# Six staging buffers, output turned on TensorE, queries' rotation in four passes, routing arithmetic in whole-array operations: one change to a two-layer attention and expert kernel

**Trace summary.** How to read it: one execution, slowest core, us unless ns; L and a number is a source line. 1 busy time by engine, 2 the same in 40 slices (tenths; PEclk the granted TensorE clock), 3 DMA queues, 4 the chain that set the end, 5 groups by cost and what they waited for, 6 DMA issues and landing times. The chain is left out here.

```text
span 2284.3 us, 43252 instructions
## 1 busy us (share of the span) xinstructions
PE 1939.4 (85%) x17023; PEld 1251.0 (55%) x17023; DVE 1771.9 (78%) x2708; ACT 1252.1 (55%) x1674; POOL 1056.5 (46%) x899
## 2 busy tenths in 40 slices
PE   4499999999998999999689999655888999988786
PEld 3267777777766777777555555332335455543332
DVE  6489999999999999999387776596875655567752
ACT  4577666666666666666234443410454555457575
POOL 2456666676666667664110000527770000028773
PEclk9799999999999999999899999875999999999897
DMA  4399999999999999999850000117207544722321
GB/s 129 103 166 174 170 172 162 171 165 168 165 167 163 169 163 168 167 168 169 170 207 0 0 0 0 64 66 189 67 14 160 137 122 119 159 86 86 90 80 53
DMA packets 750408, 282.69 MB, mean 124 GB/s; under 512 B 683234, under 2 KB 738582, under 8 KB 748554
## 3 DMA queue, kind: packets, MB, share of 16 engines
q1 hardware_dynamic: 737930, 254.89, 56.9%
q0 software_dynamic: 12288, 25.21, 3.8%
HBM read 82.64 MB, written 46.33 MB: 56 GB/s over the span
## 5 line engine op out<-in xcount | busy, mean ns | idle before, releaser
L711 DVE TENSOR_TENSOR a_rows<-a_probs,a_rows 128x1024 f16<-128x1024 f32 x272 | 526.1, 1973 | 6.3 <-ACT a_rows L758 5.7
L1629 DVE TENSOR_REDUCE s_pmax<-s_MX 128x1 f32<-128x512 f32 (+3 forms) x640 | 366.2, 607 | 183.9 <-PE s_MX L1400 90.5
L750 ACT ACTIVATE a_probs<-a_S,a_negmax 128x1024 f32<-128x1024 f32 (+7 forms) x384 | 316.8, 863 | 322.6 <-DVE a_negmax L696 167.7
L1549 ACT ACTIVATE s_PT<-s_ST 128x1024 f32<-128x1024 f32 (+3 forms) x320 | 278.5, 895 | 287.6 <-PE s_ST L1422 177.0
L628 PE MATMUL a_S<-k_part,acc 128*128 128x512 f16 (+3 forms) x1920 | 386.2, 349 | 11.6 <-POOLq L562 6.4
L647 PE MATMUL a_O<-v_part,x 128*128 128x129 f16 x4368 | 276.5, 225 | 41.7 <-DVE a_out L705 30.6
L647 PEld LDWEIGHTS a_O<-v_part,x 128*128 128x128 f16 x4368 | 265.4, 100 | 51.4 <-DVE a_out L705 37.9
L1400 PE MATMUL s_MX<-s_ks,s_qs 102*128 102x512 bf16 (+3 forms) x640 | 226.0, 374 | 74.9 <-DVE s_pmax L1629 52.8
L694 DVE TENSOR_REDUCE a_piecemax<-a_S 128x1 f32<-128x1024 f32 (+7 forms) x256 | 252.7, 987 | 42.2 <-PE a_S L628 31.4
L758 ACT CAST a_rows<-a_probs 128x1024 f16<-128x1024 f32 x272 | 271.9, 1048 | 19.5 <-DMA x<-a_rows 11.4
L628 PEld LDWEIGHTS a_S<-k_part,acc 128*128 128x128 f16 x1920 | 174.0, 98 | 160.8 <-ACT a_probs L750 7.6
(11 more groups left out here) (210 smaller groups left out, 3286.2 us busy)
## 6 DMA issues: line engine op xcount, KB each, us to landing
xe<-zeros SPq DMA_DIRECT2D x8, 1024.0 KB, 17.2
s_rows<-xe SPq DMA_DIRECT2D x32, 256.0 KB, 3.1
ye<-s_res SPq DMA_DIRECT2D x32, 256.0 KB, 2.2
s_qs<-qd SPq DMA_DIRECT2D x96, 64.0 KB
s_wgu<-in_gate SPq DMA_DIRECT2D x32, 192.0 KB, 3.2
s_wgu<-in_up SPq DMA_DIRECT2D x32, 192.0 KB, 3.9
s_wd<-in_down SPq DMA_DIRECT2D x32, 192.0 KB, 4.2
s_ks<-kd SPq DMA_DIRECT2D x18, 256.0 KB
```

The costliest lines, as they stand in the source:

```text
L711: v.tensor_tensor(rows[:, n % NR, HALF:], probs[:, n % NP, :], rows[:, n % NR, 0:HALF], ALU.subtract).then_inc(s["rows_low"], 1)
L750: ins = act.activation(probs[:, n % NP, here], S[USE["piece", n] % NS][:, here], ACT.Exp, bias=negmax[:, u % 4, e:e + 1])
L1549: act.activation(PT[:, u % 2, 2 * pr:2 * pr + 2, q0:CH], ST[pr][:, :, q0:CH], ACT.Exp).then_inc(s["exp_done"], 1)
L1629: ins = v.tensor_reduce(pmax[:, j % 2, hd, tt, r:r + 1], MX[n % 2][:, 0:w], AX.X, ALU.max)
```

**Starting point.**

| | before |
|---|---|
| time, median of 3 (lowest to highest) | 2288.22 us (2287.9 to 2290.24) |
| profiled execution: time, span | 2286.14 us, 2284.3 us |
| TensorE busy (matmul) | 1939.4 us, 85% |
| VectorE busy | 1771.9 us, 78% |
| ScalarE busy | 1252.1 us, 55% |
| GpSimd busy | 1056.5 us, 46% |
| mean granted TensorE clock | 0.934 of full speed |

**Computes.**

```python
# layer 0 attention: rotated queries and keys, causal softmax, shared k and v
q = (xn @ Wq).reshape(b, n, h, dh).transpose(0, 2, 1, 3)
k, v = (xn @ Wkv)[..., :dh], (xn @ Wkv)[..., dh:]
q = (q * cos + rotate_half(q) * sin) * dh ** -0.5
k = k * cos + rotate_half(k) * sin
attn = softmax(where(causal, -max, einsum('bhid,bjd->bhij', q, k)))
out = einsum('bhij,bjd->bhid', attn, v).transpose(0, 2, 1, 3).reshape(b, n, h * dh) @ Wo
# layer 0 network: W = LUT[4-bit code] * scale of its block of 32
inter = gelu_tanh(xt @ Wg.T) * (xt @ Wu.T); out = inter @ Wd.T
# layer 1 attention: q, k, v = x @ W + b; scores + slope * distance; softmax; @ Wo + bo
# layer 1 experts
topw, topi = top_k(softmax(xf @ router_weight), 8); topw = topw / topw.sum(-1)
order = argsort(topi.reshape(-1)); pos = arange(m * 8) - starts[se]   # place in its expert
valid = pos < CAP                                                      # CAP = 128
out = sum over valid choices of topw * (silu(x @ gate_e) * (x @ up_e)) @ down_e
# each sublayer: x = x + s * silu(f) on layer-normed x
```

**Change tried.** In `setup_phase` the staging buffers are six instead of two, x's turned copy is stored in two halves, and ScalarE's weight casts (`wide_high`) are placed two to each of the first three key/value steps, so none is left behind the last. In `attention0_phase` the buffers of probabilities `NP` go from 3 to 4 and those of rows `NR` from 5 to 4; the output is turned by f16 transposes on TensorE into the ring of three score buffers `S`, and copied out by ScalarE, instead of by a DMA transpose; GpSimd's rotation has four passes in four units instead of five in three, its two casts and the multiplication of scales being ScalarE's now; ScalarE waits for maxima once for each piece. In `project1_phase` the running sum over earlier tiles is one of four tiles at a time with more matmuls instead, the places of the choices are found by three whole-array operations in place of 16 rounds, the exponent of the router comes at the first projection step instead of the sixth, and values are made among the projections and copied by ScalarE, their bias being added in `layer1_stream` to the context.

```diff
 setup_phase
-        wide = sb("wide", [P, 2, KT, CH])
+        wide = sb("wide", [P, NW, KT, CH])          # NW = 6
...
-            sp.wait_ge(s["x_low"], NT // 2)
-            for part in range(2):
-                sp.dma_start(mem.xTd[part], xT[part][:]).then_inc(s["x_out"], 16)
-            for n in range(6, 8):
-                load_wide(n)
+            for half in range(2):
+                sp.wait_ge(s["x_low"], NT // 4 * (half + 1))
+                for part in range(2):
+                    now = slice(N // 2 * half, N // 2 * (half + 1))
+                    sp.dma_start(mem.xTd[part][:, :, now], xT[part][:, :, now]).then_inc(s["x_out"], 16)
...
                 elif e[0] == "k":
+                    if n < 3:
+                        wide_high(2 + 2 * n)
                     keys(n)
                 else:
                     values(n)
                     if n < 3:
-                        wide_high(2 + n)
-            for n in range(5, 8):
-                wide_high(n)
+                        wide_high(3 + 2 * n)
 attention0_phase
-        NS, NP, NR, NPT = 3, 3, 5, 6
+        NS, NP, NR, NPT = 3, 4, 4, 6
...
+        def split(k):
+            return [k - LAG - 1] if 0 <= k - LAG - 1 <= LAST else []
...
-        for u in range(len(UNITS)):
-            USES += [("piece", 2 * u), ("piece", 2 * u + 1)]
-            if u in ASK:
-                USES.append(("ask", ASK[u]))
+        for k in range(STEPS):
+            if k <= LAST:
+                USES += [("piece", 2 * k), ("piece", 2 * k + 1)]
+                if k in ASK:
+                    USES.append(("ask", ASK[k]))
+            USES += [("turn", u) for u in split(k)]
...
 gpsimd
                 if step == 0:
                     pool.wait_ge(s["rope_in"], TABLES[g])
                     pool.wait_ge(s["qraw_in"], m + 1)
-                    for x, y in ((straight, cos), (crossed, sin)):
-                        ...
+                    turn_by(straight, cos)
+                elif step == 1:
+                    turn_by(crossed, sin)
                     pool.sem_inc(s["rope_done"], 1)
-                elif step == 1:
+                elif step == 2:
                     if m >= 3:
                         pool.wait_ge(s["scores_done"], 2 * (first_unit(m - 3) + 4))
-                    own(pool.tensor_tensor(straight, straight, crossed, ALU.add))
-                    own(pool.tensor_copy(high, straight))
+                    pool.tensor_tensor(straight, straight, crossed, ALU.add).then_inc(s["q_summed"], 1)
                 else:
+                    pool.wait_ge(s["q_high"], m + 1)
                     own(pool.tensor_tensor(low, straight, high, ALU.subtract))
...
-                for step in range(3):
-                    if k - 2 - step in ASK:
-                        rotate(ASK[k - 2 - step], step)
-                if k - 1 in FIELDS:
-                    unpack(*FIELDS[k - 1])
+                for step in range(4):
+                    if k - 1 - step in ASK:
+                        rotate(ASK[k - 1 - step], step)
+                if k - 3 in FIELDS:
+                    scale_fields(*FIELDS[k - 3])
+                if k - 4 in FIELDS:
+                    weights_low(*FIELDS[k - 4])
 tensor
+            def turn_output(u):
+                w = 2 * len(sides(u))
+                n = USE["turn", u]
+                pe.wait_ge(s["o_split"], u + 1)
+                slot_free(pe, n)
+                for i in range(w):
+                    ins = pe.transpose(turned(n)[:, P * i:P * (i + 1)], orow[:, u % 2, DH * i:DH * (i + 1)], ident16[:])
+                ins.then_inc(s["o_turned"], 1)
...
                 for u in weighed(k):
                     weigh(u)
+                for u in split(k):
+                    turn_output(u)
 scalar
-                    act.wait_ge(s["negmax_ready"], MAXES[u, e])
+                act.wait_ge(s["negmax_ready"], max(MAXES[u, e] for e, k0, k1, c0 in segments(u, p)))
...
+            def take_turned(u):
+                w = 2 * len(sides(u)) * DH
+                act.wait_ge(s["o_turned"], u + 1)
+                if u >= 3:
+                    act.wait_ge(s["y_step"], u - 2)
+                act.copy(oT[:, u % 3].rearrange("p i n -> p (i n)")[:, 0:w], turned(USE["turn", u])[:, 0:w]).then_inc(s["ot_in"], 1)
...
             for k in range(STEPS + 1):
+                if k - 4 in ASK:
+                    queries_high(ASK[k - 4])
+                if k - 4 in FIELDS:
+                    weights_high(*FIELDS[k - 4])
+                if k in FIELDS and FIELDS[k][1] == 0:
+                    scale_block(FIELDS[k][0])
                 for g in finished(k - 1):
                     take_tiles(g)
+                for u in split(k - 1):
+                    take_turned(u)
 project1_phase
-                if n == 5:
+                for t in VALUES_AT(n):
+                    act.wait_ge(s["v_done"], t + 1)
+                    act.copy(mem.v1[:, t, :, 0:HD], VALUES[t % 2].rearrange("p (h d) -> p h d", d=HD)).then_inc(s["v_free"], 1)
+                if n == 0:
                     act.wait_ge(s["shifted"], 1)
                     act.activation(prob[:], prob[:], ACT.Exp).then_inc(s["exped"], 1)
...
-            own(v.tensor_copy(seen[:, 1, :], mask[:, 0, :]))
-            for t in range(2, NT):
-                own(v.tensor_tensor(seen[:, t, :], seen[:, t - 1, :], mask[:, t - 1, :], ALU.add))
+            own(v.tensor_reduce(fours[:], mask[:].rearrange("p (g a) e -> p g e a", a=TPC), AX.X, ALU.add))
+            own(v.tensor_copy(seen[:, 1, :], fours[:, 0, :]))
+            for g in range(2, NC):
+                own(v.tensor_tensor(seen[:, g, :], seen[:, g - 1, :], fours[:, g - 1, :], ALU.add))
...
-            own(v.tensor_copy(pos[:], LP[:]))
-            for t in range(NT):
-                own(v.tensor_tensor(hit[:], eid..., idxf[:, t, :]..., ALU.is_equal))
-                own(v.tensor_tensor(hit2[:], hit[:], pos[:, t, :]..., ALU.mult))
-                own(v.tensor_reduce(posk[:, t, :], hit2[:], AX.X, ALU.add))
-                v.wait_ge(s["v_done"], t + 1)
-                v.tensor_tensor(mem.v1[:, t, :, 0:HD], VALUES[t % 2]..., bv[:]..., ALU.add).then_inc(s["v_free"], 1)
+            own(v.tensor_tensor(hit[:], eids, idxf[:]..., ALU.is_equal))      # [P, NT, TOPK, E], bf16
+            own(v.tensor_scalar(pos[:], LP[:], float(CAP), None, ALU.min))
+            own(v.tensor_tensor(hit[:], hit[:], pos[:]..., ALU.mult))
+            own(v.tensor_reduce(posk[:], hit[:], AX.X, ALU.add))
```

More of the change, by code:

```diff
@@ L91, in setup_phase @@
         sem = lambda n: ctx.enter_context(nc.semaphore("s0_" + n))
+        NW = 6
         xn = sb("xn0", [P, NT, D])
@@ L109, in setup_phase @@
         VP = [ps(f"VP{i}", [P, CH]) for i in range(2)]
-        names = ("x_in0 x_in1 const_in rope_in wide_in0 wide_in1 wide_scaled wide_high wide_free x_out pool dve rstd_ready both_ready stat_ready "
+        names = ("x_in0 x_in1 const_in rope_in wide_scaled wide_high wide_free x_out pool dve rstd_ready both_ready stat_ready "
                  "xn_ready xg_ready turned high g_low x_low k_done k_free k_turned k_high v_done v_high v_out")
-        s = {n: sem(n) for n in names.split()}
+        s = {n: sem(n) for n in [f"wide_in{i}" for i in range(NW)] + names.split()}
         block = ctx.enter_context(nc.Block())
@@ L140, in load_wide @@
             def load_wide(n):
-                if n >= 2:
-                    sp.wait_ge(s["wide_free"], n - 1)
+                arrived = s[f"wide_in{n % NW}"]
+                if n >= NW:
+                    sp.wait_ge(s["wide_free"], n - NW + 1)
                 if n < 4:
                     for q in range(4):
-                        sp.dma_start(wide[:, n % 2, :, P * q:P * (q + 1)],
-                                     io["Wq"][4 * n + q].rearrange("(k p) n -> p k n", p=P)).then_inc(s[f"wide_in{n % 2}"], 16)
+                        sp.dma_start(wide[:, n % NW, :, P * q:P * (q + 1)],
+                                     io["Wq"][4 * n + q].rearrange("(k p) n -> p k n", p=P)).then_inc(arrived, 16)
                 else:
                     rows = slice(4 * DH * (n - 4), 4 * DH * (n - 3))
-                    sp.dma_start(wide[:, n % 2].rearrange("p k n -> p (k n)").rearrange("p (h c) -> p h c", h=4),
-                                 io["Wo"][rows, :].rearrange("(h d) c -> d h c", d=DH)).then_inc(s[f"wide_in{n % 2}"], 16)
+                    sp.dma_start(wide[:, n % NW].rearrange("p k n -> p (k n)").rearrange("p (h c) -> p h c", h=4),
+                                 io["Wo"][rows, :].rearrange("(h d) c -> d h c", d=DH)).then_inc(arrived, 16)
             load_wide(0)
@@ L156, in _ @@
             sp.dma_start(sin[:], io["sin"]).then_inc(s["rope_in"], 16)
-            for n in range(2, 6):
+            for n in range(2, 8):
                 load_wide(n)
-            sp.wait_ge(s["x_low"], NT // 2)
-            for part in range(2):
-                sp.dma_start(mem.xTd[part], xT[part][:]).then_inc(s["x_out"], 16)
```

(102 more changed lines are left out.)

61 lines of the change are left out of this document (25 added, 36 removed).

**After the run.** Slower: a run takes 2.1% more time than it did.

The changed kernel takes 2336.59 us in the median (2332.14 to 2339.78) against 2288.06 us for the kernel before on the same chips: a ratio of 1.0212, 95% interval 1.0191 to 1.0233. It is 2.1% slower. The profiled execution has a span of 2337.9 us, with a mean granted TensorE clock of 0.925 where it was 0.934.

A forecast was written before the change was run, and what follows sets the result against it. Layer 0's attention was taken as close to bound by VectorE (busy 962 of 1030 us) and TensorE (938). Gains in attention, setup and routing: 2288 - 20 - 12 - 33 = 2223 us, range 2190 to 2256.

The forecast's parts named there:

- I expect 1010 us instead of 1030: 20 us gained: Layer 0's attention, from 100 to 1130 us: less VectorE work against more TensorE transposes, 20 us gained.
- VectorE's low parts: Layer 0's attention: 1973 ns each, partly from GpSimd running alongside; less GpSimd work shortens VectorE's share by some 30 us.
- the added transposes: Layer 0's attention: four more transposes a unit on TensorE, 0.3 us a unit, 40 us in all.
- Setup: Before the first query matmul: six buffers and earlier casts give back about half of TensorE's 22.6 us wait, 12 us.
- The routing: Routing, with VectorE the path to the phase's end: three terms of 9, 10 and 14 us, 33 in all.
- The wait for the exponent: Routing: VectorE's wait of 11.7 us for the exponent shrinks by 9 us.
- the sums over earlier tiles: Routing: the chain of 14 sums shrinks from 13.8 us to about 4, a gain of 10 us.
- the whole-array passes: Routing: 16 rounds, 40 us, become three passes over 8192 values, an estimated 26 us, a gain of 14 us.
- The way to the other side: Layer 0's attention: turned outputs in score buffers delay scores, 0.45 us a unit, 61 us, 2304 us total; slower given 0.03.

**Why the prediction was wrong.**

The main cause of the measured outcome is one wait. The change gave ScalarE the multiplication of each block's scales for the network's weights, near the head of its list in the unit (one of 136 steps of attention) that follows the load; before, GpSimd did it three units after the load. The load itself went one unit later, behind two DMA transposes. ScalarE stood there 15 times, 134.5 us in all, with exponents, high parts and the copy of the turned output behind it in its list, and TensorE stood 135.6 us for ScalarE. With the multiplication alone moved two units later the kernel took 2224.5 us instead of 2336.6, 2.7% less than the kernel before; and with the wait alone put into the kernel before, that one went from 2288.1 to 2382.7 us.

- **The step that failed** is the first one, "I expect 1010 us instead of 1030: 20 us gained" in layer 0's attention. It added up what each engine has to do, and saw the three kinds of GpSimd passes only as work taken away. The wait for the scales was no term of the sum: it did not ask what the new owner of those passes has to wait for, where they stand in its list, and when their input lands. Attention took 78 us longer, between the first query matmul and the network's first instruction, and not 20 less.
- **The work itself was forecast the right way, and too small.** With the multiplication two units later, attention took 1015 us against 1052 before, 36 us gained for 20 forecast. VectorE's low parts went from 526.1 to 484.9 us busy, 41 us less for some 30 forecast. TensorE was busy for 479.4 of the 500 us from 100 to 600 us; the added transposes did cost it 50.7 us for 40 forecast, and the granted clock there was 1.00 where it had been 0.98. The whole kernel then took 2224.5 us, against 2223 forecast; that the two are so close is luck, since 16 us more in attention met 18 us less in the other two places.
- **Setup**, where six staging buffers and earlier casts were to give 12 us, gave 5.6. TensorE's wait ahead of the first query matmul did fall by half, from 22.6 to 11.3 us, but its last keys and values ended at 64.8 us instead of 59.0. The casts now stand ahead of them in ScalarE's list, which may be the reason; no run shows it alone.
- **The routing** of rows to experts was to give 33 us and gave 21.3. The wait for the exponent gave 10.2 us, the sums over earlier tiles about 10.5 and the whole-array passes 16, all about as forecast or better. Two terms were missing. One is a new wait of 11.75 us, for matmuls that stand behind twelve projections in TensorE's list, with values now made between them. The other is the tail: from the last of the passes that find the places to the first send of rows went 8.8 us, where it had been 3.6.
- **The way to the other side** that was named, scores held back by turned outputs in the ring of three buffers, costs nothing alone: without ScalarE's wait for the scales, TensorE waited 7.7 us for exponents in all, where that way had reckoned with 61, and turning on TensorE made the kernel 20 us faster than turning by DMA (2224.5 against 2244.7 us). With that wait it was 19 us slower (2336.6 against 2317.2 us), so that the wait costs 112 us with the ring and 72 without. Why is open: TensorE stood nearly as long for ScalarE in both kernels with the wait, 135.6 and 133.1 us.
- **Four buffers of probabilities** instead of three, with four of rows instead of five, were worth 4.5 us (2224.5 against 2229.0 us), barely more than the spread. Nothing was forecast for them.
- The forecast left 3% for a slower kernel. A load that is issued one unit ahead of its use, on a queue that two transposes hold for 4.8 us in each unit, deserved more than that. In the trace ScalarE was idle for 7.25 us at a stretch while work that was ready stood behind the scales in its list, so a wait that is moved onto ScalarE has to be priced as a wait of all that stands behind it. The Trainium skill's page "Perfetto Trace Analysis", section "Tensor Engine Instruction (MATMUL, LD_WEIGHTS)", says that the execution queues of VectorE, ScalarE and GpSimd are strictly first in, first out; the trace agrees.

Three things were not taken apart. The spread of the rotation over four units was not run by itself. The later load and the multiplication's place in ScalarE's list were not moved one without the other in the kernel before. And the 112 us that the wait costs are not split exactly between the waits and the clock: the granted clock from 100 to 600 us was 0.93 with the wait and 1.00 without it, and the queries' matmuls were busy for 121.4 us with it and 92.9 without. A set of 48 of them took 4.57 us right behind a wait, and 2.85 us in the kernel without it.

**What to carry to other kernels.**

When work moves from an engine with time to spare to one that feeds the critical engines, price the wait in front of it and not only its length: here 8 us of multiplications brought 134 us of waiting. Look up where its input is issued, what stands ahead of that in the DMA queue, and place the consumer as late as its own consumer allows; two units later, or a load ahead of two transposes, each gave back over 100 us. A profile in which all engines became less busy in a longer stretch points to one ordered list standing still: follow each engine's idle time to its releaser until an engine waits for something that is no engine.

**What the runs showed of the hardware.**

A load issued behind two DMA transposes on the same queue started when they had left it: the transposes held the queue for 4.78 us from 607.53 us, and the load began at 612.36 us. Issued ahead of them, the load let ScalarE wait 2.9 us instead of 9.0 on average. The Trainium skill's page "DMA: Bandwidth & Descriptors", section on queues, rings and completion order, states that descriptors are consumed in ring order on each DMA engine; the queue's rows agree in the order of starting, and say nothing of the order of finishing.

The pass that makes the low parts, the same instruction on the same shapes, took 1973 ns on average before, 1595 in the changed kernel, 1821 without the wait and 1636 without the wait and with three buffers of probabilities. GpSimd was busy alike in the last two (342.8 and 342.5 us from 200 to 800 us), so the amount of its work alone does not set the length. When the passes of the two engines meet may matter; no run takes that apart.

In these traces TensorE's matmuls ran slower right after it had stood idle. In the changed kernel, 48 query matmuls behind an idle stretch of 7.3 us took 4.57 us. The granted clock was 1.00 up to that stretch, 0.50 in the first 2.3 us of the matmuls (the lower of the two levels, 1.2 GHz), 0.70 on average in the next 2.3 us, and 1.00 again after them. In the kernel with the load ahead of the transposes, the idle stretch was 3.1 us and the same matmuls took 4.22 us. In the one with the scales two units later, they came after 0.2 us idle, at a granted clock of 1.00, and took 2.85 us.
